# A graph layer on one core: three engines take another order in a period, and the vector sums move to another PSUM bank

## The chip, the cores and the metric

The kernel runs on one core of a Trainium2 chip. The metric is the device time of one execution in microseconds (us); the median of several executions is compared before and after.

## The reference

A message-passing layer over 12,500 nodes and 412,500 edges, sorted by destination. For each edge two small networks (10 to 16 to 512, and 10 to 16 to 384) make the weights of the edge's own little matrices, and the features of its two end nodes (8 scalars and 8 vectors each) go through them:

```
w  = relu(emb @ fc1_w1 / sqrt(10)) @ fc1_w2 / 4        # Wss, Wvv, Wsv, Wvs: 16 x 8 each
s_t = a1 * (s1 . Wss + vdot1 . Wvv)                    # vdot1: v1 along the edge's direction r
v_t = a1 * ((s1 . Wsv) r + v1 . Wvs)
w2 = relu(emb @ fc2_w1 / sqrt(10)) @ fc2_w2 / 4        # Ass, Avv, Bss, Bvv, Csv, Cvs: 8 x 8 each
scal, gates = from s_t and (v_t along r);  vecs = (s_t . Csv) r + v_t . Cvs
edge_out = [tanh(scal), vecs * tanh(gates)] * edge_weight
out = layernorm(x + segment_sum(edge_out, dst))
```

## The kernel before

A tile is 1024 edges, 8 on each of 128 partitions; there are 403 tiles, and one period of the kernel's main loop brings each of several tiles one stage further. At a period of tile i, called `two`, the tile i+2 is `zero`, i+1 is `one`, i-1 is `three` and i-2 is `four`. Each engine has its own list of steps for a period, written out by hand, and runs it in that order; between engines stand semaphores, one count a tile. A wait in the code (`wait_ge`) holds the instruction behind it, and with it everything later on that engine.

The stages of one tile:

- `hidden` (TensorE) makes the hidden layers, ScalarE and GpSimd split them into bf16 parts, a DMA turns them. `dst_rows_made` brings the destination nodes' rows by a one-hot matrix that ScalarE makes (`row_shifts`, `off_rows`, `hot_rows`); GpSimd gathers the source nodes' rows.
- `fill(a, kind, ring)` (TensorE, 8 matmuls) writes 128 columns of an edge's weights for 1024 edges into one of the two halves of `pw` in PSUM. Kinds 0 to 3 belong to the first network, 4 to 6 to the second. A fill waits until VectorE has read what was in its half.
- VectorE multiplies each fill with the features: `vector_products` (kind 0, L1181 and L1185), `scalar_products` (1, L1192), `cross_products` (2, L1200), `dot_products` (3, L1208), `gate_products` (4 and 5, L1223), `out_products_vector` and `out_products_scalar` (6, L1233 and L1240).
- The products are summed over the inputs by TensorE, as transposes that accumulate in PSUM (`added`, L913): `vector_sums` (4 transposes, then 20 in `vector_sums_rest`), `scalar_sums` (16), `gate_sums` (16), `out_sums` (16). ScalarE copies each sum to SBUF (`vector_sums_out`, `scalar_sums_out`, `gate_sums_out`, `out_sums_out`), and TensorE turns it back (`vector_sums_turned`, `scalar_sums_turned`, `four_sums_turned`).
- VectorE puts the vectors together: `cross_sum` (L1216) makes `sv`, `vt_first` (L1254) multiplies it with the direction, `vt_second` (L1260) adds the turned vector sums `vs`, `vt_dot_first` (L1266) and `vt_dot_second` (L1270) take the part along the direction, which goes into `M` beside the scalar sums that ScalarE's `scalar_sums_back` copies there. `gate_products` reads `M`, `out_products_vector` reads `VT`.
- For `four`: `four_sums_back` (ScalarE: tanh and a copy), `q_first`, `q_second` and `messages_vector` (VectorE), `messages_scalar` (GpSimd), `scatter` on TensorE (one-hot matmuls into a window) and `scatter` on VectorE (adds the window to the accumulator, at a place that `first`, a value loaded at L1382, gives).

PSUM bank `p1` holds the turned vector sums `vs` and scalar sums `st_ps`, the turned out sums and gates, and the scatter window; bank `p3` holds what VectorE alone uses (`r_near`, the directions, and `q_near`). Where two engines use one bank, waits keep them apart, whichever columns they touch: that is why `vector_sums_turned` waits for `th_out`, `osum_out` and `vt_done`, and why `scatter` and `scalar_sums_turned` wait for `vt_done`.

VectorE's order in a period is: vector products, scalar products, cross products, `q_first`, dot products, `q_second`, `bring_directions` (L1249), `cross_sum`, `messages_vector`, first gate product, `vt_first`, second gate product, load of `first`, `vt_second`, out products (vector), `vt_dot_first`, out products (scalar), `scatter`, `vt_dot_second`.

The program counts the first and last few periods out one by one and loops over pairs of periods in between. Another branch of the code (`is_general`) is for edges that spread too far and isn't taken here.

Of the kernel before, what the change touches and what calls it, by code (L numbers as in the profile page):

```python
# [6 lines left out]
G = 8  # L7
# [3 lines left out]
C = 8  # L11
# [20 lines left out]
def build_gnn_layer(nc, x, src, dst, emb_t, vec, weight, fc1_w1, fc1_w2, fc2_w1, fc2_w2, out):  # L32
    N = x.shape[0]
# [41 lines left out]
    with ExitStack() as ctx:  # L75
# [105 lines left out]
        vs_ps = p1[:, 0:3 * G * C]  # L181
        vs = vs_ps.rearrange("p (k t w) -> p k t w", k=3, t=G)
        r_near = p3[:, 0:2 * 3 * G].rearrange("p (a t k) -> p a t k", a=2, k=3)
        q_near = p3[:, 2 * 3 * G:2 * 3 * G + 3 * G * C].rearrange("p (k t w) -> p k t w", k=3, t=G)
        st_ps = p1[:, 3 * G * C:4 * G * C]
# [480 lines left out]
        def _(act):  # L666
# [142 lines left out]
            def program(is_general):  # L809
                def body(at, i):  # L810
# [17 lines left out]
                    if three_on is not None:  # L828
                        emb_first(three_on)
                    if turning is not None:  # L830
                        row_shifts(turning)
                        off_rows(turning)
                    if four is not None:
                        out_sums_out(four)
                    if turning is not None:
                        hot_rows(turning)
# [11 lines left out]
                    if two is not None:  # L848
                        vector_sums_out(two)
                    if two is not None:  # L850
                        scalar_sums_out(two)
# [6 lines left out]
                    if two is not None:  # L858
                        scalar_sums_back(two)
# [12 lines left out]
        def _(pe):  # L872
# [63 lines left out]
            def vector_sums_turned(a):  # L936

                pe.wait_ge(vs_t_out, a.n(1, 1))
                wait(pe, th_out, a.n(1, -1))
                wait(pe, osum_out, a.n(1, -1))  # L940
                wait(pe, vt_done, a.n())
                nc.tensor.transpose(vs_ps[:, 0:P], vs_t[:, 0, :], identity[:, :])
                nc.tensor.matmul(vs_ps[:, P:P + P // 2], vs_t[:, 1, :], halves[:, :], start=True, stop=True
                                 ).then_inc(vs_back, 1)
# [10 lines left out]
            def scalar_sums_turned(a, before):  # L955
                pe.wait_ge(st_t_out, a.n(1, 1))
                pe.wait_ge(vt_done, a.n(1, 1))
                if before is not None:
                    pe.wait_ge(acc_done, before)
                nc.tensor.matmul(st_ps, st_t[:, :], halves[:, :], start=True, stop=True).then_inc(st_back, 1)  # L960
# [22 lines left out]
            def four_sums_turned(a, windows, more):  # L983
# [4 lines left out]
                pe.wait_ge(vt_done, a.upto(1, 2))  # L988
# [13 lines left out]
            def scatter(a, beside, is_general):  # L1002
# [3 lines left out]
                if beside is not None:  # L1006
                    pe.wait_ge(vt_done, beside.n(1, 1))
# [11 lines left out]
            def program(is_general):  # L1019
                windows, more = (NW, 1) if is_general else (1, 0)  # L1020

                def body(at, i):
                    zero, one, two, three, four = (stage(at, by, i) for by in (2, 1, 0, -1, -2))
                    if four is not None:
                        out_sums(four)
                    if zero is not None:
                        hidden(zero, is_general)
# [24 lines left out]
                    if two is not None:  # L1052
                        vector_sums_turned(two)
                        scalar_sums(two)
# [9 lines left out]
                    if four is not None:  # L1064
                        scatter(four, two, is_general)
                    if three is not None:
                        gate_sums(three, two)
                    if one is not None:
                        if three is not None:
                            pe.wait_ge(po_done, three.n(2, 2))  # L1070
                        elif two is not None:
                            pe.wait_ge(pc_done, two.n(1, 1))
                        fill(one, 1, 1 - at.par)
                    if two is not None:
                        scalar_sums_turned(two, None if four is None else four.n(windows, windows + more))
# [18 lines left out]
        def _(dve):  # L1094
# [156 lines left out]
            def vt_first(a):  # L1251
                dve.wait_ge(r_moved, a.n(1, 1))
                dve.wait_ge(sv_done, a.n(1, 1))
                nc.vector.tensor_tensor(VT[:, a.par, :, :, :], sv[:, :, :].unsqueeze(1).broadcast_to([P, 3, G, C]),  # L1254
# [95 lines left out]
            def program(is_general):  # L1350
                def body(at, i):
# [5 lines left out]
                    if two is not None:  # L1357
                        vector_products(two, ring)
                        scalar_products(two, ring)
                    if i == 0:  # L1360
# [16 lines left out]
                    if two is not None:  # L1377
                        vt_first(two)
                    if three is not None:
                        gate_products(three, 1, ring)  # L1380
                    if four is not None and not is_general:
                        first = nc.vector.value_load(base_i[0:1, bass.ds(four.index(), 1)], min_val=0, max_val=N - 1)  # L1382
                    if two is not None:
                        vt_second(two)
                    if three is not None:
                        out_products_vector(three, ring)
                    if two is not None:
                        vt_dot_first(two)
                    if three is not None:
                        out_products_scalar(three, ring)  # L1390
# [5 lines left out]
                    if three is not None and not is_general and three.is_last():  # L1396
                        one_hot(three)
                    if two is not None:
                        vt_dot_second(two)
# [70 lines left out]
```

## Time and profile before

| | |
|---|---|
| median of 3 runs | 6136.4 us (6133.59 to 6136.49) |
| the profiled execution, its own time | 6133.25 us |
| its span, first to last instruction | 6131.4 us |
| VectorE busy | 5934.3 us (97%) |
| TensorE busy (matmuls) | 5654.5 us (92%) |
| GpSimd busy | 5017.6 us (82%) |
| ScalarE busy | 4016.2 us (66%) |

Busy time is the union of the recorded durations of an engine's instructions. A recorded duration ends when the result is written; the next instruction of the engine can start before that. DVE is VectorE, PE TensorE's matmuls, PEld its weight loads, ACT ScalarE, POOL GpSimd; DVEq is VectorE's instruction queue, in which waits, loads of registers and branches run. L1254 is line 1254.

### The profile page before, as it was taken

What the parts mean: (1) busy time and instruction counts of PE and PEld (TensorE: products, weight loads), DVE (VectorE), ACT (ScalarE), POOL (GpSimd) and SP (SyncE); (2) the same over time, 40 slices, a digit from 0 to 9 for tenths busy, and PEclk for the clock granted to TensorE, in tenths of its full rate; (3) what the DMA queues carried; (4) which work ended last, traced back from release to release, by engine and by line L of the source; (5) the groups of instructions that cost most, each with busy time, mean ns of one, the idle gap of its engine ahead of it and who ended that gap; (6) DMA issues with size and microseconds to landing.
All of it is one profiled execution on the core that took longest, in us unless ns stands there. A gap on an engine that the chain in (4) does not pass through costs nothing.

```text
span 6131.4 us, 217175 instructions
## 1 busy us (share of the span) xinstructions
PE 5654.5 (92%) x67802; PEld 5486.5 (89%) x67802; DVE 5934.3 (97%) x7731; ACT 4016.2 (66%) x12090; POOL 5017.6 (82%) x6869
## 2 busy tenths in 40 slices
PE   0799999999999999999999999999999999999993
PEld 0699999999999999999999999999999999999993
DVE  4899999999999999999999999999999999999994
ACT  0566666666666666666666666666666666666661
POOL 1788888888888888888888888888888888888880
PEclk9999999999999999999999999999999999999996
DMA  4444444444444444444444444444444444444440
GB/s 90 82 97 93 96 96 93 96 93 96 97 92 96 94 94 97 93 96 94 95 97 93 96 96 93 97 93 96 95 94 96 93 96 97 92 96 93 96 94 17
DMA packets 1625996, 566.60 MB, mean 92 GB/s; under 512 B 1490408, under 2 KB 1574344, under 8 KB 1625543
## 3 DMA queue, kind: packets, MB, share of 16 engines
q1 hardware_dynamic: 1522789, 513.10, 39.7%
q0 software_dynamic: 103168, 53.03, 6.9%
q8 instruction: 18, 0.29, 0.0%
q14 instruction: 21, 0.17, 0.0%
HBM read 300.54 MB, written 5.61 MB: 50 GB/s over the span
## 4 chain that ended last, share of the span: by engine, by line
DVE 30%; issue 30%; PE 25%; POOL 6%; DVEq 4%; SPq 2%; DMA 0%; ACT 0%; POOLq 0%; ACTq 0%
PE p L913 11%; PE pw L908 7%; DVE prods L1223 6%; DVE prods L1185 5%; PE p L999 5%; POOL nodes L602 3%; DVE prods L1192 3%; DVE prods L1181 3%; DVE prods L1200 3%; DVEq L1382 2%; DVE p L1282 2%; DVE p L1277 2%; DVE vtr L1266 2%; DVE VT L1254 2%; SPq L430 1%
## 5 line engine op out<-in xcount | busy, mean ns | idle before, releaser
L602 POOL DMA_INDIRECT nodes<-x_rows,idx x3224 | 3114.5, 966 | 567.6 <-issue 512.3
L913 PE MATMUL p<-identity,prods 128*128 128x128 f32 x29016 | 3530.3, 274 | 0.7 <-ACT gates_t L763 0.7
L913 PEld LDWEIGHTS p<-identity,prods 128*128 128x128 f32 x29016 | 3198.1, 143 | 23.1 <-issue 1.1
L908 PE MATMUL pw<-w_stack,hid_t 128*128 128x128 bf16 x22568 | 1662.4, 220 | 185.4 <-DVE prods L1223 136.6
L908 PEld LDWEIGHTS pw<-w_stack,hid_t 128*128 128x128 bf16 x22568 | 1398.9, 98 | 268.9 <-DVE prods L1223 186.7
L1223 DVE TENSOR_TENSOR prods<-pw,M 128x1024 f32<-128x1024 f32 x806 | 967.3, 1200 | 0.2 <-PE pw L908 0.2
L1181 DVE TENSOR_TENSOR prods<-pw,V 128x2048 f32<-128x2048 f32 x403 | 914.5, 2269 | 13.2 <-PE pw L908 13.2
L792 ACT ACTIVATE off_hot<-node_iota,off_base 128x42 f32<-128x42 f32 x3216 | 752.5, 317 | 13.0
L751 ACT ACTIVATE st_t<-p 128x128 f32<-128x128 f32 x403 | 111.8, 277 | 946.6 <-PE p L913 946.6
L1233 DVE TENSOR_TENSOR prods<-pw,VT 128x1536 f32<-128x1536 f32 x403 | 701.4, 1740 | 0.1
L1208 DVE TENSOR_TENSOR prods<-pw,S 128x1024 f32<-128x1024 f32 x403 | 485.7, 1205 | 0.5 <-PE pw L908 0.5
L1200 DVE TENSOR_TENSOR prods<-pw,S 128x1024 f32<-128x1024 f32 x403 | 484.4, 1202 | 0.0
L1192 DVE TENSOR_TENSOR prods<-pw,S 128x1024 f32<-128x1024 f32 x403 | 484.5, 1202 | 0.0
L1185 DVE TENSOR_TENSOR prods<-pw,V 128x1024 f32<-128x1024 f32 x403 | 484.4, 1202 | 0.0
L1216 DVE TENSOR_REDUCE sv<-prods 128x64 f32<-128x1024 f32 x403 | 482.5, 1197 | 0.0
L689 ACT ACTIVATE off_row<-dstb,row_shift 126x1024 bf16<-126x1024 int32 x403 | 464.0, 1151 | 13.2
L695 ACT ACTIVATE hot_t<-off_row 126x1024 bf16<-126x1024 bf16 x403 | 421.3, 1045 | 0.1
L885 PE MATMUL ph<-w_stack,emb_stack 96*128 96x32 bf16 x3224 | 248.6, 209 | 165.0 <-DMA emb_stack<-emb_parts 165.0
L885 PEld LDWEIGHTS ph<-w_stack,emb_stack 96*128 96x128 bf16 x3224 | 251.9, 163 | 165.5 <-DMA emb_stack<-emb_parts 165.5
L763 ACT ACTIVATE gates_t<-p 128x128 f32<-128x128 f32 x403 | 111.8, 278 | 393.1 <-PE p L913 393.1
L734 ACT ACTIVATE hid_parts<-hid 128x768 bf16<-128x768 f32 x403 | 340.1, 844 | 39.3 <-ACT hid L720 32.5
L561 POOL TENSOR_TENSOR vr<-V,r 128x384 f32<-128x384 f32 x403 | 351.7, 873 | 7.9 <-issue 0.7
(129 smaller groups left out, 7651.7 us busy)
## 6 DMA issues: line engine op xcount, KB each, us to landing
dstb<-in_dst SPq DMA_DIRECT2D x403, 504.0 KB
nodes<-x_rows,idx POOLq DMA_INDIRECT x3224
emb_stack<-emb_parts SPq DMA_DIRECT2D x2418, 20.0 KB
emb<-in_emb_t SPq DMA_DIRECT2D x403, 40.0 KB
hid_t<-hid_parts SPq DMA_TRANSPOSE x806
idx<-in_src SPq DMA_DIRECT2D x403, 4.0 KB
xw<-x SPq DMA_DIRECT2D x403, 7.9 KB
vecs<-in_vec SPq DMA_DIRECT2D x403, 12.0 KB
```

The source lines that it names most:

```text
L602: nc.gpsimd.indirect_dma_start(nodes[:, p, t, side, :], None, x_rows, bass.IndirectOffsetOnAxis(ap=idx[:, p, side, t:t + 1], axis=0)).then ...
L792: nc.scalar.activation(off_hot[:, t, :], node_iota[:, :], ACT.Square, bias=off_base[:, t:t + 1]).then_inc(off_hot_done, 1)
L885: mm = nc.tensor.matmul(hid_ps[:, t, :], emb_stack[:, p, t:SUPER:G], w1_stack[:, :], start=True, stop=True)
L908: mm = nc.tensor.matmul(pw[:, slot, t, :], hid_t[:, layer, a.par, t, :], w2_stack[:, lo:lo + W], start=True, stop=True)
L913: return nc.tensor.matmul(out, column, identity[:, :], start=first, stop=last, is_transpose=True)
L1181: nc.vector.tensor_tensor(prod_v01.rearrange("p u k t w -> p k t u w"), wts.unsqueeze(1).broadcast_to([P, 2, G, 2 * C, C]), V[:, p, 0:2, : ...
L1185: nc.vector.tensor_tensor(prod_v2.rearrange("p u t w -> p t u w"), wts, V[:, p, 2, :, :].unsqueeze(3).broadcast_to([P, G, 2 * C, C]), ALU. ...
L1192: nc.vector.tensor_tensor(prod_s[:, :, 0, :, :].rearrange("p u t w -> p t u w"), weights(a, 1, ring).rearrange("p t (u w) -> p t u w", w=C ...
L1200: nc.vector.tensor_tensor(prod_c, weights(a, 2, ring).rearrange("p t (w u) -> p t w u", w=C), S[:, a.par, :, 0:2 * C].unsqueeze(2).broadca ...
L1208: nc.vector.tensor_tensor(prod_s[:, :, 1, :, :].rearrange("p u t w -> p t u w"), weights(a, 3, ring).rearrange("p t (u w) -> p t u w", w=C ...
L1223: nc.vector.tensor_tensor(prod_g[:, :, half, :, :].rearrange("p u t w -> p t u w"), weights(a, 4 + half, ring).rearrange("p t (u w) -> p t ...
L1233: nc.vector.tensor_tensor(prod_o[:, :, 0:3, :, :].rearrange("p u k t w -> p k t u w"), wts.unsqueeze(1).broadcast_to([P, 3, G, C, C]), VT[ ...
```

## The change

TensorE: a tile's second fill (kind 1) moves from the end of the period before to a place behind `out_sums`; `scalar_sums_turned` moves to the next period (for `three`), behind that fill; `vector_sums_turned` moves from ahead of `scalar_sums` to behind `scatter`, and `scatter` moves up to behind `scalar_sums`. ScalarE: `out_sums_out` and `scalar_sums_back` (now for `three`) come ahead of `row_shifts`, and `hot_rows` moves behind `vector_sums_out`. VectorE: `vt_dot_first` and `vt_dot_second` move to the next period, on either side of the scalar products; the load of `first` moves between the gate products; `scatter`, then `vt_first` and `vt_second` one behind the other, come behind the second gate product. `vs` moves to bank `p3`, `st_ps` to other columns of `p1`. The waits change with it: `vector_sums_turned` waits for `r_moved`, `msg_done` of two tiles before and `vtr_done`; `vt_first` waits for `vs_back`; four waits on `vt_done` go.

```diff
-        vs_ps = p1[:, 0:3 * G * C]
+        vs_ps = p3[:, 0:3 * G * C]
-        r_near = p3[:, 0:2 * 3 * G].rearrange("p (a t k) -> p a t k", a=2, k=3)
-        q_near = p3[:, 2 * 3 * G:2 * 3 * G + 3 * G * C].rearrange("p (k t w) -> p k t w", k=3, t=G)
-        st_ps = p1[:, 3 * G * C:4 * G * C]
+        q_near = p3[:, 3 * G * C:6 * G * C].rearrange("p (k t w) -> p k t w", k=3, t=G)
+        r_near = p3[:, 6 * G * C:6 * G * C + 6 * G].rearrange("p (a t k) -> p a t k", a=2, k=3)
+        st_ps = p1[:, 7 * G * C:8 * G * C]
...
                     if three_on is not None:
                         emb_first(three_on)
+                    if four is not None:
+                        out_sums_out(four)
+                    if three is not None:
+                        scalar_sums_back(three)
                     if turning is not None:
                         row_shifts(turning)
                         off_rows(turning)
-                    if four is not None:
-                        out_sums_out(four)
-                    if turning is not None:
-                        hot_rows(turning)
...
                     if two is not None:
                         vector_sums_out(two)
+                    if turning is not None:
+                        hot_rows(turning)
                     if two is not None:
                         scalar_sums_out(two)
...
-                    if two is not None:
-                        scalar_sums_back(two)
...
             def vector_sums_turned(a):
                 pe.wait_ge(vs_t_out, a.n(1, 1))
-                wait(pe, th_out, a.n(1, -1))
-                wait(pe, osum_out, a.n(1, -1))
-                wait(pe, vt_done, a.n())
+                pe.wait_ge(r_moved, a.n(1, 1))
+                wait(pe, msg_done, a.n(2, -2))
+                wait(pe, vtr_done, a.n())
...
             def scalar_sums_turned(a, before):
                 pe.wait_ge(st_t_out, a.n(1, 1))
-                pe.wait_ge(vt_done, a.n(1, 1))
...
-                pe.wait_ge(vt_done, a.upto(1, 2))
...
-            def scatter(a, beside, is_general):
+            def scatter(a, is_general):
...
-                if beside is not None:
-                    pe.wait_ge(vt_done, beside.n(1, 1))
...
                     if four is not None:
                         out_sums(four)
+                    if two is not None:
+                        if four is not None:
+                            pe.wait_ge(po_done, four.n(2, 2))
+                        elif three is not None:
+                            pe.wait_ge(pc_done, three.n(1, 1))
+                        fill(two, 1, at.par)
+                    if three is not None:
+                        scalar_sums_turned(three, None if five is None else five.n(windows, windows + more))
                     if zero is not None:
                         hidden(zero, is_general)
...
                     if two is not None:
+                        scalar_sums(two)
+                    if four is not None:
+                        scatter(four, is_general)
+                    if two is not None:
                         vector_sums_turned(two)
-                        scalar_sums(two)
...
-                    if four is not None:
-                        scatter(four, two, is_general)
                     if three is not None:
                         gate_sums(three, two)
-                    if one is not None:
-                        if three is not None:
-                            pe.wait_ge(po_done, three.n(2, 2))
-                        elif two is not None:
-                            pe.wait_ge(pc_done, two.n(1, 1))
-                        fill(one, 1, 1 - at.par)
-                    if two is not None:
-                        scalar_sums_turned(two, None if four is None else four.n(windows, windows + more))
...
             def vt_first(a):
                 dve.wait_ge(r_moved, a.n(1, 1))
                 dve.wait_ge(sv_done, a.n(1, 1))
+                dve.wait_ge(vs_back, a.n(1, 1))
...
                         vector_products(two, ring)
+                    if three is not None:
+                        vt_dot_first(three)
+                    if two is not None:
                         scalar_products(two, ring)
+                    if three is not None:
+                        vt_dot_second(three)
...
                         gate_products(three, 0, ring)
-                    if two is not None:
-                        vt_first(two)
+                    if four is not None and not is_general:
+                        first = nc.vector.value_load(base_i[0:1, bass.ds(four.index(), 1)], min_val=0, max_val=N - 1)
                     if three is not None:
                         gate_products(three, 1, ring)
...
                             scatter(four, first)
-                    if three is not None and not is_general and three.is_last():
-                        one_hot(three)
                     if two is not None:
-                        vt_dot_second(two)
+                        vt_first(two)
+                        vt_second(two)
+                    if three is not None:
+                        out_products_vector(three, ring)
+                        out_products_scalar(three, ring)
+                        if not is_general and three.is_last():
+                            one_hot(three)
```

## Rows read from the trace of the kernel before

**Rows 1.** Windows, one long stretch: length, busy PE, PEld, DVE, ACT, POOL, granted clock:

```profile
232.96:5998.75 5765.79, 5577.51 (x67025) 5413.61 (x67024) 5765.79 (x7583) 3958.59 (x11960) 4945.87 (x6770) 1.00 0.48 95
```

**Rows 2.** VectorE's timeline over one period: start us, duration us, instruction:

```profile
3007.48 2.27 DVE L1181 TENSOR_TENSOR prods<-pw,V 128x2048 f32<-128x2048 f32 x1
...
3010.81 1.20 DVE L1192 TENSOR_TENSOR prods<-pw,S 128x1024 f32<-128x1024 f32 x1
...
3017.36 0.33 DVE L1254 TENSOR_TENSOR VT<-sv,p 128x192 f32<-128x192 f32 x1
3017.62 1.21 DVE L1223 TENSOR_TENSOR prods<-pw,M 128x1024 f32<-128x1024 f32 x1
3018.76 0.33 DVE L1260 TENSOR_TENSOR VT<-VT,p 128x192 f32<-128x192 f32 x1
...
3021.55 0.18 DVE L1293 TENSOR_TENSOR acc<-acc,p 32x42 f32 x1
3021.65 0.35 DVE L1270 TENSOR_REDUCE M<-vtr 128x64 f32<-128x192 f32 x1
3021.93 2.27 DVE L1181 TENSOR_TENSOR prods<-pw,V 128x2048 f32<-128x2048 f32 x1
```

**Rows 3.** VectorE's timeline in the first iteration:

```profile
194.94 1.21 DVE L1216 TENSOR_REDUCE sv<-prods 128x64 f32<-128x1024 f32 x1
196.25 0.35 DVE L1254 TENSOR_TENSOR VT<-sv,p 128x192 f32<-128x192 f32 x1
199.85 0.35 DVE L1260 TENSOR_TENSOR VT<-VT,p 128x192 f32<-128x192 f32 x1 [3.25 <-PE p L943]
200.24 0.35 DVE L1266 TENSOR_TENSOR vtr<-VT,p 128x192 f32<-128x192 f32 x1
```

**Rows 4.** Two lines' view: semaphore instructions in VectorE's queue, durations in ns:

```profile
L1253 DVEq EVENT_SEMAPHORE  x403: 21/21/21, 196.2 to 6007.3; - x135
L1259 DVEq EVENT_SEMAPHORE  x403: 21/21/21, 196.6 to 6009.0; - x135
```

**Rows 5.** The chain that ended last, same period: VectorE's queue, start us, us:

```profile
3016.43 0.30 DVEq L1382
```

**Rows 6.** TensorE's timeline in the same period, weight loads and one matmul group:

```profile
3012.06 0.54 PEld L908 LDWEIGHTS pw<-w_stack,hid_t 128*128 128x128 bf16 x8
3012.56 2.17 PEld L913 LDWEIGHTS p<-identity,prods 128*128 128x128 f32 x20
3014.70 0.99 PEld L908 LDWEIGHTS pw<-w_stack,hid_t 128*128 128x128 bf16 x16
3015.72 0.14 PEld L942 LDWEIGHTS p<-identity,vs_t 128*128 128x128 f32 x1
...
3015.89 0.33 PE L943 MATMUL p<-halves,vs_t 128*128 128x64 f32 x2
3015.95 1.79 PEld L913 LDWEIGHTS p<-identity,prods 128*128 128x128 f32 x16
3017.70 0.54 PEld L908 LDWEIGHTS pw<-w_stack,hid_t 128*128 128x128 bf16 x8
3018.88 0.45 PEld L908 LDWEIGHTS pw<-w_stack,hid_t 128*128 128x128 bf16 x8 [0.64 <-DVE prods L1223]
3019.43 0.67 PEld L999 LDWEIGHTS p<-hot,msg 128*32 128x32 f32 x16
3020.16 1.73 PEld L913 LDWEIGHTS p<-identity,prods 128*128 128x128 f32 x16
```

**Rows 7.** Waits of ScalarE: total us, times, longest us:

```profile
ACT hid_parts L740 <- POOL hid_rest L591: 20.0, 33, 2.7
```

**Rows 8.** Timeline of VectorE and ScalarE in one of the late periods:

```profile
3195.30 2.27 DVE L1181 TENSOR_TENSOR prods<-pw,V 128x2048 f32<-128x2048 f32 x1
...
3203.67 0.37 ACT L746 ACTIVATE vs_t<-p 128x256 f32<-128x256 f32 x1
```

**Rows 9.** The page's groups: busy us, mean ns, idle us before and its releaser:

```profile
L751 ACT ACTIVATE st_t<-p 128x128 f32<-128x128 f32 x403 | 111.8, 277 | 946.6 <-PE p L913 946.6
```

More of the change, by code:

```diff
@@ L1022, in body @@
                 def body(at, i):
-                    zero, one, two, three, four = (stage(at, by, i) for by in (2, 1, 0, -1, -2))
+                    zero, one, two, three, four, five = (stage(at, by, i) for by in (2, 1, 0, -1, -2, -3))
                     if four is not None:
                         out_sums(four)
+                    if two is not None:
[6 more added lines that the diff above has]
+                        scalar_sums_turned(three, None if five is None else five.n(windows, windows + more))
                     if zero is not None:
@@ L1376, in body @@
                         gate_products(three, 0, ring)
-                    if two is not None:
-                        vt_first(two)
+                    if four is not None and not is_general:
+                        first = nc.vector.value_load(base_i[0:1, bass.ds(four.index(), 1)], min_val=0, max_val=N - 1)
                     if three is not None:
                         gate_products(three, 1, ring)
[L1381 to L1390, printed above, removed]
                     if four is not None:
```

## The prediction

> **What bounds the kernel now.** I read the busy times of a long stretch first, then VectorE's instructions over one period, then TensorE's over the same period, then the few places at the start and the end where VectorE does wait. The long stretch holds 399 periods between the start and the drain: 5765.79 us, and VectorE is busy in all 5765.79 of them; TensorE is busy 5577.51, ScalarE 3958.59, GpSimd 4945.87, and TensorE's granted clock is 1.00 throughout [rows 1]. A period is 14.45 us (5765.79 / 399, and the distance of the two starts of L1181 [rows 2]), and VectorE sets it alone.
>
> The reader should check that "busy" is not hidden waiting. In one period VectorE's instructions start in an unbroken row, the first of the period at 3007.48 and the first of the next at 3021.93 [rows 2]. Each recorded end lies about 0.07 us behind the next start: L1254 starts at 3017.36, is recorded for 0.33 us, and the next instruction starts 0.26 us after it [rows 2]. So the cost of an instruction is the distance between starts, 0.26 us for a 192-element one, and the last 0.07 us of its record overlap with the next. An order in which nothing is removed can therefore gain nothing in these periods. It can only keep the row unbroken or break it.
>
> **The change, VectorE.** Its 20 instructions in a period stay the same in kind and size; the question is which neighbours now depend on each other. Now `vt_first` (L1254) and `vt_second` (L1260) have the second `gate_products` (1.14 us) between them [rows 2]. After the change they are neighbours, and `vt_second` adds into what `vt_first` has just written, with a wait on `vt_part`. The overlap of 0.07 us is then lost, and the wake-up is added. The cover is gone, and nothing else stands in its place.
>
> No row shows this pair as neighbours. Two kinds of rows come near it. In the first iteration L1260 (199.85, 0.35 us) is followed by L1266, which needs it, at 200.24: 0.39 us from start to start and 0.04 us from recorded end to start [rows 3]. In the same iteration L1216 (194.94, 1.21 us) is followed by L1254, which needs it, at 196.25, that is 0.10 us after the recorded end [rows 3]. The difference is where the wait sits. For L1254 the wait on `sv_done` (L1253) is an instruction of its own in VectorE's queue, and so is the wait on `vt_part` ahead of `vt_second` (L1259); both have 403 records [rows 4]. For L1266 the wait has no record of its own. The new pair goes through L1259, so I take the 0.10. The pair then costs 0.33 + 0.10 from start to start in place of 0.26: 0.17 us more. The lower bound is 0.33 + 0.04 - 0.26 = 0.11, the upper one 0.35 + 0.10 - 0.26 = 0.19 (the longer record is that of the first iteration [rows 3]). There are 403 tiles: 403 x 0.17 = 68.5 us, with bounds of 44 and 77.
>
> The Trainium skill (VectorE: DVE Perf Modes, section "The DRAIN you can't avoid") reports a chain of copies that took the same time with a semaphore after each as with one after the last, and says that the semaphore "costs nothing extra". By that rule the pair would cost nothing and the time would stay; it is a rival below, and the rows of this trace, 0.39 us against 0.26, speak against it.
>
> The other moves on VectorE have something between a result and its reader, as now: `vt_dot_first` and `vt_dot_second` have the scalar products between them (1.1 us), the two q steps keep the dot products. The load of `first` moves between the two gate products. Its record of 0.30 us at 3016.43 lies in VectorE's queue beside the first gate product [rows 5], and so it will again; without that cover it costs its 0.30. I cost these moves at nothing.
>
> **The change, TensorE.** `vector_sums_turned` moves from ahead of `scalar_sums` to behind `scatter`, and `vt_first` now waits for it. So the question is whether it ends in time. From VectorE's scalar products to `vt_first` lie, in the new order, the row from L1192 to L1254 (3010.81 to 3017.36, 6.55 us), `vt_dot_second` (0.28), the second gate product (1.14) and `scatter` (0.10) [rows 2]: 8.07 us. The scalar products start 3.59 us into the period (3.33 from L1181 to L1192, and `vt_dot_first` at 0.26), their record is 1.20 us long [rows 2], and its end releases the fourth fill (`pss_done`). So TensorE has 6.87 us from there.
>
> Its work in that stretch, from the starts of the weight loads [rows 6]: wake-up 0.05 (the load at 3018.88 against the end of L1223 at 3017.62 + 1.21 [rows 2]), fill 0.50 (3012.06 to 3012.56), 20 transposes 2.14, two fills 0.99, scalar sums 1.75 (3015.95 to 3017.70), scatter 0.73, the turn 0.50 to its recorded end (3015.72 to 3015.89 + 0.33), and 0.10 for VectorE's wake-up, since the wait on `vs_back` can sit in the queue like that of L1253. Sum 6.76, so 0.11 us are left. The scatter sums, for which VectorE's `scatter` waits, end half a microsecond before it. TensorE also has to be at the fourth fill in time. By the same rows its period now begins with the out sums (1.75 after a wake-up near 0.1), the second fill 0.50, the turn of the scalar sums near 0.2, hidden and destination rows near 0.5 each, the third fill 0.50, the four turns near 0.3 and four transposes 0.44: 4.8 us, against 3.59 + 1.20 + 0.05 = 4.84 where the scalar products release it. That holds, barely. The second fill ends near 2.6 us, 1 us ahead of its reader.
>
> The scalar sums also wait for ScalarE's copy `vs_t`. Now TensorE takes it at 3015.72, 8.24 us into the period [rows 6]; in the new order the chain ahead of it starts 0.1 to 0.15 later (one more fill ahead of the four turns), so 8.39, and TensorE is there at 4.84 + 0.50 + 2.14 + 0.99 = 8.47. Good in most periods. But 33 times ScalarE waits for GpSimd's `hid_rest` ahead of it [rows 7], and in such a period (it starts at 3195.30) `vs_t` ends at 3203.67 + 0.37, that is 8.74 us in [rows 8]. There the scalar sums start at 8.80, 0.33 late; 0.11 of that is slack and 0.22 reaches VectorE: 33 x 0.22 = 7 us. Now it costs nothing, since its reader `vt_second` starts only 11.28 us in (3018.76) [rows 2].
>
> **The change, ScalarE and the rest.** `hot_rows` moves behind `vector_sums_out`, into the time in which ScalarE waits for the scalar sums, 946.6 / 403 = 2.35 us a period [rows 9]; its reader on TensorE comes a period later. If that room were gone, it would sit on the path of the scalar sums. `scalar_sums_back` moves to the next period's start, and its reader, the first gate product, starts 9.3 us into that. Both at nothing. The DMA issues, GpSimd's order and SyncE's order stay; vs in p3 changes no instruction, only which waits are needed.
>
> **Sum.** 68.5 + 7 = 75 us. The first and last iterations gain and lose a few tenths each. The profiled execution took 6133.25 us, so 6208; the median shown is 3.15 us above that execution, so 6211.
>
> **Rivals.**
> 1. *The turn of the vector sums is late in every period.* Only 0.11 us separate it from `vt_first`. Its four waits, two of which may be queue instructions of 0.10 us like L1253's, would bring it 0.1 us over, and a late start of the fourth fill as much again: 0.1 to 0.2 us x 403 = 40 to 80 us on top, 6250 to 6290. For it speaks how thin the margin is; against it that TensorE's queue is filled ahead while the 16 scalar sums run.
> 2. *The lower bound holds.* The wake-up is 0.04 as at L1266 [rows 3], against which stands the record of L1259, and GpSimd's late periods are taken up by the longer period: 44 us, 6180.
> 3. *Not slower: the pair costs nothing.* `vt_second` starts 0.26 us after `vt_first`, as neighbours without a wait do [rows 2], although it waits for it. Then VectorE's row stays unbroken and the time is 6136, within 0.2%. It decides if the pair's distance is under 0.29 us (0.03 x 403 = 12 us, 0.2%). Each row with such neighbours says 0.39 or more [rows 3]. The section of the skill quoted above would have it so.
> 4. *Faster.* There is no idle VectorE time to take away in 5765.79 us [rows 1]; I see no mechanism.
> 5. *Something larger.* Another order can close a loop over ScalarE and GpSimd that I took as open, at 0.4 us a period or more: 6300 and above. The sums above find no such loop, and TensorE's spare time (0.64 us ahead of the fill at 3018.88 [rows 6]) speaks against it.
>
> **How the numbers follow.** Forecast 0.60, with a range of its own of 6195 to 6235; rival 1 0.19, rival 2 0.12, rival 3 0.04, rival 4 0.01, rival 5 0.04. The predicted time is 6211. The range from 6176 to 6268 takes in the lower bound of the pair, and the upper one (77) with the 7 us of late periods and the first half of rival 1: 0.60 + 0.12 + about half of 0.19, some 0.8. 0.2% (12 us) is about what a measurement of this kernel can tell from no change. Faster by more than that 0.01 (rival 4), within it 0.05 (rival 3 and a little for a cheaper pair), slower 0.94.
>
> **What would show it.** Right: a period of 14.6 us; L1260's successor pair at 0.43 us from start to start; about 0.1 us of VectorE idle ahead of `vt_second` put down to nothing outside; TensorE waiting at the out sums for VectorE, some 0.8 us a period, and hardly at the last fill. Wrong: idle time ahead of `vt_first` put down to the turn of the vector sums in most periods (rival 1), or a pair at 0.26 us (rival 3). What would make the prediction wrong is above all the margin of 0.11 us, a difference of sums that each have an error of some hundredths.

## The result and the profile after

The changed kernel takes 6227.94 us (median of 8; 6224.89 to 6230.87), the kernel before beside it 6135.47 us: a ratio of 1.0151, 95% interval 1.014 to 1.0162, or 92.5 us more. The profiled execution took 6227.58 us, with a span of 6225.7 us. Line numbers shift: `vt_first` is now L1253, `vt_second` L1259, `out_products_vector` L1231, the first instruction of a period L1179.

The same long stretch in windows: length, busy PE, PEld, DVE, ACT, POOL, granted clock.

```profile
232.96:5998.75 5765.79, 5494.16 (x65966) 5250.21 (x65963) 5717.71 (x7460) 3934.82 (x11782) 4887.96 (x6677) 1.00 0.47 93
```

VectorE was busy in all of it [rows 1] and is now idle for 48.08 us, with fewer instructions done, at the same clock. Where the row breaks is seen in VectorE's timeline (start us, duration us). The first three lines are the end of one period, the next five the whole of an ordinary one, the last three stand in one where GpSimd is late.

```profile
3081.62 0.18 DVE L1292 TENSOR_TENSOR acc<-acc,p 32x42 f32 x1
3081.75 0.35 DVE L1253 TENSOR_TENSOR VT<-sv,p 128x192 f32<-128x192 f32 x1
3082.21 0.35 DVE L1259 TENSOR_TENSOR VT<-VT,p 128x192 f32<-128x192 f32 x1
...
3084.74 2.28 DVE L1179 TENSOR_TENSOR prods<-pw,V 128x2048 f32<-128x2048 f32 x1
...
3096.30 0.18 DVE L1292 TENSOR_TENSOR acc<-acc,p 32x42 f32 x1
3096.40 0.33 DVE L1253 TENSOR_TENSOR VT<-sv,p 128x192 f32<-128x192 f32 x1
3096.84 0.36 DVE L1259 TENSOR_TENSOR VT<-VT,p 128x192 f32<-128x192 f32 x1
...
3099.38 2.28 DVE L1179 TENSOR_TENSOR prods<-pw,V 128x2048 f32<-128x2048 f32 x1
...
3257.59 0.19 DVE L1292 TENSOR_TENSOR acc<-acc,p 32x42 f32 x1
3258.02 0.35 DVE L1253 TENSOR_TENSOR VT<-sv,p 128x192 f32<-128x192 f32 x1 [0.24 <-issue]
3258.48 0.35 DVE L1259 TENSOR_TENSOR VT<-VT,p 128x192 f32<-128x192 f32 x1
```

In the ordinary period the pair stands 0.44 us apart (3096.40 to 3096.84) where a neighbour had 0.26 [rows 2]: the first record ends at 3096.73 and the second starts 0.1 us behind it. No idle time is printed for a gap that short; it shows only between starts. In the first period `vt_first` starts 0.13 us behind `scatter` instead of 0.10 and the pair takes 0.46; in the late one 0.43 us go by ahead of `vt_first`.

Over 350 periods, from start to start, there are three kinds: 175 ordinary ones of 14.630 us, every second one; 150 of 14.684, the ones between; and 25 late ones of 15.056, each in the place of one of 14.684. The mean period is 14.683 us against 14.451, and 0.233 x 403 = 94 us is the whole change (spans: 6225.7 against 6131.4). By place, in the mean: from `vt_first` to `vt_second` 0.261 became 0.449, from there to the next instruction 0.262 became 0.272, from `scatter` to the instruction behind it, now `vt_first`, 0.105 became 0.142; the rest moves by under 0.005 each.

Waits of the changed kernel: total us, times, longest us.

```profile
PE p L913 <- DVE prods L1238: 271.0, 403, 1.1
PE pw L908 <- DVE prods L1221: 0.3, 1, 0.3
DVE VT L1253 <- issue: 7.1, 29, 0.2
```

The semaphore instructions ahead of `vt_first` and `vt_second` in VectorE's queue, as in [rows 4], durations in ns:

```profile
L1252 DVEq EVENT_SEMAPHORE  x403: 49/50/50, 203.5 to 6106.0; - x135
L1258 DVEq EVENT_SEMAPHORE  x403: 21/21/21, 204.0 to 6106.6; - x135
```

TensorE has its slack at the out sums, 271.0 / 403 = 0.67 us a period, and none at the last fill, where the kernel before waited 0.64 in the period shown [rows 6]. `vt_first` has a printed idle time ahead of it 29 times; the pair's wait is its own record in the queue, as it was [rows 4]. `vt_first` has one wait more than before, and the record of its queue is 50 ns long instead of 21.

Why `vt_first` is late is seen on TensorE, where the recorded end of the turn (L943) counts. TensorE's out sums, the weight loads of its scalar sums (PEld) and its turn, and ScalarE's `vs_t` (L746), in three periods: a slower one that starts at 3070.07, the ordinary one of 3084.74, and a late one of 3245.95.

```profile
3070.28 1.96 PE L913 MATMUL p<-identity,prods 128*128 128x128 f32 x16 [0.73 <-DVE prods L1238]
...
3078.01 0.37 ACT L746 ACTIVATE vs_t<-p 128x256 f32<-128x256 f32 x1
3078.49 1.73 PEld L913 LDWEIGHTS p<-identity,prods 128*128 128x128 f32 x16
...
3081.28 0.33 PE L943 MATMUL p<-halves,vs_t 128*128 128x64 f32 x2
...
3084.88 1.97 PE L913 MATMUL p<-identity,prods 128*128 128x128 f32 x16 [0.62 <-DVE prods L1238]
...
3092.60 0.37 ACT L746 ACTIVATE vs_t<-p 128x256 f32<-128x256 f32 x1
3093.09 1.73 PEld L913 LDWEIGHTS p<-identity,prods 128*128 128x128 f32 x16
...
3095.89 0.33 PE L943 MATMUL p<-halves,vs_t 128*128 128x64 f32 x2
...
3253.74 0.63 ACT L740 ACTIVATE hid_parts<-hid_rest 128x512 bf16<-128x512 f32 x1 [0.31 <-POOL hid_rest L591]
3254.28 0.37 ACT L746 ACTIVATE vs_t<-p 128x256 f32<-128x256 f32 x1
3254.79 1.94 PE L913 MATMUL p<-identity,prods 128*128 128x128 f32 x16 [0.27 <-ACT vs_t L746]
3257.55 0.33 PE L943 MATMUL p<-halves,vs_t 128*128 128x64 f32 x2
```

The out sums start 0.21 us into the slower period and 0.14 into the ordinary one, and the turn ends 11.54 and 11.48 us in (11.551 and 11.477 in the mean). `vt_first` never starts less than 0.135 us behind that end in 350 periods. It could start at 11.653, behind `scatter`; in the slower period 11.551 + 0.137 = 11.688 is later.

TensorE does not carry the late out sums to the turn by itself: the load of the fourth fill starts 4.86 us into both kinds of period. ScalarE does. In the slower periods `vs_t` ends 8.31 us in, and the first load of the scalar sums starts 0.112 to 0.113 us behind it each time, at 8.43. In the ordinary ones `vs_t` ends at 8.22, and the load starts at 8.35, behind the two fills without a break. ScalarE is 0.07 to 0.08 us later from its copy to `M` on, which waits for TensorE, and loses another 0.13 us ahead of `hid_parts` (L734); 0.095 us of it is left at `vs_t`. Both losses stand beside register instructions that the slower and the late periods have in the queue and the ordinary ones have not: on TensorE at the wait of the out sums (L975), on ScalarE ahead of L734, 197 times each, once for each pair of periods in the loop. PEldq is the queue in which TensorE's weight loads stand; the third line is an idle time of ScalarE.

```profile
L975 PEldq EVENT_SEMAPHORE  x206: 51/51/51, 220.2 to 6119.0; - x103
L975 PEldq FUSED_REGOPS  x197: 37/37/42, 250.8 to 6006.8; - x197
ACT hid_parts L734 <- ACT hid L720: 32.5, 197, 0.2
```

The first load of the out sums starts 0.086 us behind the start of that register instruction, 0.208 us into the period, and at 0.135 where there is none. No run takes these instructions away.

In the late period GpSimd's `hid_rest` holds ScalarE as well: `vs_t` ends 8.69 us in, the scalar sums start at 8.80, and the turn ends at 11.924.

### The profile page after: what moved, and what is told of

Same layout as the page of the kernel before. It is cut to its first block, busy times and chain, and to the rows that moved or that the text cites. A ratio compares the mean times of both kernels' runs of the same rounds, so it can differ in the third digit from the quotient of the medians.

```text
span 6225.7 us, 216773 instructions
## 1 busy us (share of the span) xinstructions
PE 5659.7 (91%) x67802; PEld 5407.2 (87%) x67802; DVE 5978.6 (96%) x7731; ACT 4051.2 (65%) x12090; POOL 5027.6 (81%) x6869
## 4 chain that ended last, share of the span: by engine, by line
DVE 54%; issue 34%; DVEq 7%; SPq 2%; PE 2%; DMA 0%; POOL 0%; ACT 0%; ACTq 0%; POOLq 0%
DVE prods L1179 14%; DVE prods L1221 12%; DVE prods L1183 7%; DVE prods L1238 4%; DVEq L1382 4%; DVE M L1269 2%; DVE p L1281 2%; DVE p L1276 2%; DVE VT L1253 2%; DVE vtr L1265 2%; DVE prods L1231 1%; DVEq L334 1%; SPq L430 1%; DVE acc L1292 1%; DVE prods L1198 1%
## 5 line engine op out<-in xcount | busy, mean ns | idle before, releaser
L913 PE MATMUL p<-identity,prods 128*128 128x128 f32 x29016 | 3534.6, 274 | 301.0 <-DVE prods L1238 271.0
L913 PEld LDWEIGHTS p<-identity,prods 128*128 128x128 f32 x29016 | 3160.1, 141 | 404.9 <-ACT gates_t L763 187.5
L908 PE MATMUL pw<-w_stack,hid_t 128*128 128x128 bf16 x22568 | 1594.6, 219 | 7.5 <-DMA hid_t<-hid_parts 6.0
L1221 DVE TENSOR_TENSOR prods<-pw,M 128x1024 f32<-128x1024 f32 x806 | 942.0, 1210 | 1.7 <-PE pw L908 1.7
L1179 DVE TENSOR_TENSOR prods<-pw,V 128x2048 f32<-128x2048 f32 x403 | 919.1, 2281 | 11.0 <-PE pw L908 11.0
L1231 DVE TENSOR_TENSOR prods<-pw,VT 128x1536 f32<-128x1536 f32 x403 | 705.5, 1751 | 0.0
L768 ACT ACTIVATE osum_t<-p 128x256 f32<-128x256 f32 x403 | 154.9, 384 | 824.7 <-PE p L913 824.7
L1190 DVE TENSOR_TENSOR prods<-pw,S 128x1024 f32<-128x1024 f32 x403 | 490.6, 1217 | 0.0
L1206 DVE TENSOR_TENSOR prods<-pw,S 128x1024 f32<-128x1024 f32 x403 | 490.4, 1217 | 0.0
L1198 DVE TENSOR_TENSOR prods<-pw,S 128x1024 f32<-128x1024 f32 x403 | 488.9, 1213 | 0.0
L549 POOL TENSOR_TENSOR msg<-th,late 128x128 f32<-128x128 f32 x403 | 165.0, 409 | 292.1 <-ACT th L773 162.5
L734 ACT ACTIVATE hid_parts<-hid 128x768 bf16<-128x768 f32 x403 | 340.4, 845 | 39.1 <-ACT hid L720 32.5
```

Source lines behind the costliest of these rows:

```text
L908: mm = nc.tensor.matmul(pw[:, slot, t, :], hid_t[:, layer, a.par, t, :], w2_stack[:, lo:lo + W], start=True, stop=True)
L913: return nc.tensor.matmul(out, column, identity[:, :], start=first, stop=last, is_transpose=True)
L1179: nc.vector.tensor_tensor(prod_v01.rearrange("p u k t w -> p k t u w"), wts.unsqueeze(1).broadcast_to([P, 2, G, 2 * C, C]), V[:, p, 0:2, : ...
L1190: nc.vector.tensor_tensor(prod_s[:, :, 0, :, :].rearrange("p u t w -> p t u w"), weights(a, 1, ring).rearrange("p t (u w) -> p t u w", w=C ...
L1198: nc.vector.tensor_tensor(prod_c, weights(a, 2, ring).rearrange("p t (w u) -> p t w u", w=C), S[:, a.par, :, 0:2 * C].unsqueeze(2).broadca ...
L1206: nc.vector.tensor_tensor(prod_s[:, :, 1, :, :].rearrange("p u t w -> p t u w"), weights(a, 3, ring).rearrange("p t (u w) -> p t u w", w=C ...
```

## Experiments

The differences below are against the median of the kernel before on the same chip, 6133.83 us (runs 1 to 4), 6134.8 (5 to 8) and 6134.22 (9 to 11). Distances are means over some 350 periods, from start to start. The edits are shown without the `if` lines around the calls.

**1. The pair apart.** The changed kernel with `vt_second` behind `out_products_vector`.

```diff
 vt_first(two)
-vt_second(two)
 out_products_vector(three, ring)
+vt_second(two)
```

> The changed kernel with vt_second moved behind the vector out products, so that vt_first and vt_second are no longer neighbours; nothing else. Theory (the neighbours cost about 0.19 us a period, 0.10 of it wake-up, 0.08 lost overlap): 403 x 0.19 = 76 us go, 6228 to about 6152, and the late turn of the vector sums stays (every second period some 0.05 us longer, every fourteenth some 0.4). Rival (VectorE really waits for TensorE's turn, the pair is only where it shows): nothing goes, 6228.

6182.44 us, 1.0078 (1.0065 to 1.0092), 48.6 us more than before: between the two. The pair is gone (`vt_second` 0.261 from its neighbour), yet from `vt_first` to the out products 0.307 us go by in ordinary periods and 0.347 in the others. Timeline of TensorE and VectorE in this kernel, one ordinary period, and a fill of 8 matmuls by itself:

```profile
3013.71 0.33 PE L943 MATMUL p<-halves,vs_t 128*128 128x64 f32 x2
3013.88 1.06 PE L908 MATMUL pw<-w_stack,hid_t 128*128 128x128 bf16 x16
3014.22 0.34 DVE L1253 TENSOR_TENSOR VT<-sv,p 128x192 f32<-128x192 f32 x1
3014.53 1.76 DVE L1231 TENSOR_TENSOR prods<-pw,VT 128x1536 f32<-128x1536 f32 x1
...
3019.08 0.61 PE L908 MATMUL pw<-w_stack,hid_t 128*128 128x128 bf16 x8
```

The out products read the first of the two fills that follow the turn: 3013.88 + 0.61 = 3014.49, and they start at 3014.53. The 8th matmul's recorded end lies 0.038 us ahead of that start in the median of ordinary and of other periods alike. So once the pair is out of the way, the fill behind the turn ends last. In the changed kernel it ends 0.42 us or more ahead of its reader, and the pair hides it: the prices of the pair and of the late turn do not add up.

**2. The turn ahead of the scatter sums on TensorE**, the pair left as it is.

```diff
 scalar_sums(two)
-scatter(four, is_general)
 vector_sums_turned(two)
+scatter(four, is_general)
```

> The changed kernel with TensorE's vector_sums_turned ahead of scatter instead of behind it, so that it ends about 0.7 us earlier and scatter's sums 0.2 us later; the neighbours on VectorE stay. Theory: only the late periods go, 172 or so x 0.05 + 29 x 0.4 = 20 us, 6208, and the odd and even periods become equal. Rival (the turn is what VectorE waits for in all periods): 6228 - 92, that is 6136. Second rival (scatter's sums, 0.2 us later, become the wait): 6228 or more.

6288.98 us, 1.0252 (1.0238 to 1.0266). The expected 6208 failed, and the second rival came: the pair keeps its 0.45 to 0.46 us; the scatter sums, now last on TensorE, have taken the turn's place as the wait of VectorE:

```profile
DVE acc L1292 <- PE p L997: 42.3, 166, 1.0
```

**3. Both edits of 1 and 2.**

> Both: vt_second behind the vector out products and vector_sums_turned ahead of scatter. Theory: the two losses add up to the whole, so VectorE's row is unbroken again at 14.45 us a period and the time is that of the kernel before, 6132 to 6138. Rival (something third was lost, such as the change of bank or the split of vt_dot): it stays above 6145.

6205.61 us, 1.0115 (1.0099 to 1.013): the expectation of the time of before failed. `vt_second` is at 0.261, but from the second gate product to `scatter` 1.23 us go by in ordinary periods in place of 1.13, and 1.34 in the others. The two readers of TensorE's last stretch both stand too early on VectorE, and exchanging them only moves the wait. Part of it isn't explained: in 1 and in the changed kernel VectorE's queue passes the wait 0.042 us after the recorded end of the scatter sums, in 2 and 3 in many periods 0.28 to 0.46 us after it. Why is open.

**4. One wait fewer.** The changed kernel without `vt_second`'s wait on `vs_back`, which `vt_first` has already waited for.

```diff
 def vt_second(a):
-    dve.wait_ge(vs_back, a.n(1, 1))
     dve.wait_ge(vt_part, a.n(1, 1))
```

> The changed kernel without the second wait for vs_back in vt_second (vt_first has waited for it already), so that its wait for vt_part is the only one and is carried by the instruction itself, not by an instruction of its own in the queue. Theory (0.07 of the wake-up of 0.10 us is the queue's): the pair comes to 0.37 us from start to start, 403 x 0.07 = 28 us go, 6200. Rival (where the wait sits doesn't matter): 6228.

6202.57 us, 1.0112 (1.0097 to 1.0128), 68.7 us more than before where the changed kernel has 92.5, close to what was expected. The line of `vt_second` has no semaphore instruction any more; one of the slower periods:

```profile
3011.63 0.35 DVE L1253 TENSOR_TENSOR VT<-sv,p 128x192 f32<-128x192 f32 x1
3012.02 0.35 DVE L1258 TENSOR_TENSOR VT<-VT,p 128x192 f32<-128x192 f32 x1
```

The gap behind `vt_first`'s record is 0.035 us instead of 0.105, and the pair stands 0.370 apart in ordinary periods. The two rates of the prediction, 0.04 and 0.10, are both real; who carries the wait decides between them.

**5. The pair alone.** The kernel before with `vt_first` moved down.

```diff
 gate_products(three, 0, ring)
-vt_first(two)
 gate_products(three, 1, ring)
 first = nc.vector.value_load(...)
+vt_first(two)
 vt_second(two)
```

> The kernel before, with vt_first moved down to stand directly ahead of vt_second; nothing else changes. My theory: the price of the pair alone, with the turned vector sums on time, is the distance from vt_first to vt_second going from 0.26 to 0.44 us, so 0.18 us in each of 403 periods: 73 us more than the kernel before, about 6207 us (6200 to 6215). Rival (a dependent neighbour costs nothing beyond what every instruction pays): 6134 us. Second rival (vt_second's wait is cheap and most of what the change cost came from the late turn): 6150 to 6170 us.

6205.34 us, 1.0114 (1.0099 to 1.013), 70.5 us more.

```profile
3011.00 0.33 DVE L1254 TENSOR_TENSOR VT<-sv,p 128x192 f32<-128x192 f32 x1
3011.43 0.35 DVE L1260 TENSOR_TENSOR VT<-VT,p 128x192 f32<-128x192 f32 x1
```

The pair takes 0.436 us in every period and the period is 14.6325 us. So 70.5 of the 92.5 us are the pair, and the other 22 the late turn on top of it, with the 0.02 us that the pair itself takes longer where `vt_first` has waited.

**6 and 7. Another pair.** The kernel before, with a wait of `scalar_products` for the end of its neighbour `vector_products`, named first (6) and last (7).

```diff
 def scalar_products(a, ring):
+    dve.wait_ge(pv_done, a.n(2, 2))        # 6
     dve.wait_ge(filled[1], a.n(1, 1))
     wait(dve, st_sum, a.n())
+    dve.wait_ge(pv_done, a.n(2, 2))        # 7
```

> The kernel before, in which another instruction, the scalar products, also waits for the end of the instruction directly ahead of it on VectorE, this wait named first so that the instruction carries it itself. Nothing else changes. My theory: a wait for the neighbour carried by the instruction costs what it cost in the run with one wait, 0.370 - 0.261 = 0.109 us per period, 0.109 x 403 = 44 us: about 6178 us (6170 to 6186). Rival (it costs nothing): 6134 us. Rival (it costs the same as in a queue instruction of its own): about 6207 us.

> As the run before it, with the same wait named last, so that it becomes a queue instruction of its own ahead of the scalar products. My theory: 0.178 to 0.188 us per period as in the changed kernel, 72 to 76 us in all: about 6208 us (6198 to 6215). Rival (only the dependence counts and not who carries the wait): the same time as the run before it. Rival (nothing): 6134 us.

6180.14 us, 1.0074 (1.006 to 1.0088), and 6181.85 us, 1.0075 (1.0061 to 1.0088): 45 and 47 us. The first is as expected, the second isn't, and the trace says why: in the 394 periods of the loop no semaphore instruction of these lines stands in the queue, so there the edit of 7 did not make one. The kernel of 7:

```profile
3003.37 1.20 DVE L1185 TENSOR_TENSOR prods<-pw,V 128x1024 f32<-128x1024 f32 x1
3004.61 1.23 DVE L1193 TENSOR_TENSOR prods<-pw,S 128x1024 f32<-128x1024 f32 x1
```

The distance is 1.236 us instead of 1.131, the gap behind the record 0.035. A wait for the neighbour costs 0.105 us here too, with operands that have nothing to do with each other. Outside the loop, for the first four tiles and the last five, the edit of 7 did make one:

```profile
L1192 DVEq EVENT_SEMAPHORE  x9: 21/50/50, 171.9 to 6049.5; - x9
```

In these nine tiles the distance is 1.316 to 1.345 us, where run 6 has 1.235 to 1.249. The gap is 0.102 us in the first tile, whose record is 21 ns long, and 0.132 to 0.134 in the others with 50 ns; in run 6 it is 0.035 in all. So here too a wait costs more when it stands in the queue. The Trainium skill (VectorE: DVE Perf Modes, section "The DRAIN you can't avoid") has a chain of copies in which the semaphore "costs nothing extra"; runs 4 to 7 do not agree, with 0.105 to 0.175 us for each such wait, and for this kernel the measurement decides.

**8. No room for the turn.** The changed kernel with `hot_rows` back ahead of `four_sums_back` on ScalarE, where the kernel before has it.

> The changed kernel, with ScalarE's hot rows moved back ahead of its four evictions, where the kernel before has them; the rest of the change stays. Theory: the chain from the evictions to the turned vector sums has no room left in the changed kernel (vt_first starts 0 to 0.1 us behind its cover), so the 0.95 us of the hot rows push the turn and vt_first by 0.7 to 0.9 us in every period: 0.7 to 0.9 x 403 = 280 to 360 us, about 6510 to 6590 us. Rival (ScalarE idles ahead of those evictions, so the hot rows fill idle time): 6228 us.

6582.93 us, 1.0731 (1.0716 to 1.0746), 355 us more than the changed kernel. TensorE waits for `vs_t`, and `vt_first` starts 0.135 to 0.138 us behind the turn in every period:

```profile
3000.20 1.94 PE L912 MATMUL p<-identity,prods 128*128 128x128 f32 x16 [0.88 <-ACT vs_t L746]
3002.97 0.33 PE L942 MATMUL p<-halves,vs_t 128*128 128x64 f32 x2
3003.01 0.19 DVE L1291 TENSOR_TENSOR acc<-acc,p 32x42 f32 x1 [0.46 <-issue]
3003.44 0.35 DVE L1252 TENSOR_TENSOR VT<-sv,p 128x192 f32<-128x192 f32 x1 [0.24 <-issue]
```

So the move of `hot_rows` is what made the turn's new place possible: the room in ScalarE's chain is under 0.1 us. `hot_rows` takes 0.96 us from start to start here, and the turn ends 0.88 us later in the period than in an ordinary one of the changed kernel.

**9 and 10. Who carries the wait for the turn.** `vt_first`'s wait on `vs_back` named first, in the kernel of 1 (9) and in that of 4 (10).

```diff
 def vt_first(a):
+    dve.wait_ge(vs_back, a.n(1, 1))
     dve.wait_ge(r_moved, a.n(1, 1))
     dve.wait_ge(sv_done, a.n(1, 1))
-    dve.wait_ge(vs_back, a.n(1, 1))
```

> The run with the pair apart (vt_second behind the out products, 6182 us), with vt_first's wait for the turned sums named first among its three waits, so that the instruction itself carries it and no queue instruction ahead of it holds VectorE's queue. Theory: what that run lost on the way from vt_first to the next instruction (307 ns in odd and 347 ns in even periods instead of 261) came from the held queue; it goes, and 0.046 x 201 + 0.086 x 172 = 24 us with it: about 6158 us (6150 to 6166). Rival: whoever carries the wait, the instructions behind it come just as late: 6182 us.

> The run with one wait (vt_second without its second wait for the turned sums, 6202.6 us), with vt_first's wait for the turned sums named first as well. Theory: vt_first then starts about 0.05 us earlier where the turn is what it waits for, in the 172 even and 29 late periods, 0.05 x 201 = 10 us: about 6193 us (6188 to 6198). Rival: the dependent neighbour swallows it, 6203 us.

Run 9: 6179.88 us, 1.0073 (1.006 to 1.0087). The theory of a held queue fell: `vt_first` starts earlier, and the out products start 0.04 us behind their fill as before.

```profile
3014.22 1.06 PE L908 MATMUL pw<-w_stack,hid_t 128*128 128x128 bf16 x16
3014.57 0.34 DVE L1253 TENSOR_TENSOR VT<-sv,p 128x192 f32<-128x192 f32 x1
3014.87 1.76 DVE L1231 TENSOR_TENSOR prods<-pw,VT 128x1536 f32<-128x1536 f32 x1
```

Run 10: 6188.77 us, 1.009 (1.0075 to 1.0106), as expected. The least distance from the turn's recorded end to `vt_first` falls from 0.136 to 0.037 us, and with it the lateness of the periods in between (14.569 us against 14.561 of ordinary ones). It is 54.6 us over the kernel before: one wait dropped and one named first give back 38 of the 92.5 us.

**11. One instruction less.** The kernel before, with the copy of the directions done by ScalarE, behind `vector_sums_out`.

```diff
 # ScalarE
 vector_sums_out(two)
+bring_directions(two, four)    # waits for r_done, vtr_done, and msg_done of four
 # VectorE
-bring_directions(two)
 cross_sum(two)
```

> The kernel before, in which ScalarE and not VectorE copies the directions into PSUM, after it has evicted the turned-to-be vector sums and VectorE's messages have been read; VectorE issues one instruction less in a period, nothing else changes. Theory (VectorE's unbroken row sets the period): the copy took 0.085 us from start to start, 0.085 x 403 = 34 us, about 6101 us (6098 to 6106). Rival (TensorE, which is busy 14.06 of 14.45 us, sets it together with VectorE): 6115 to 6135 us. Rival (ScalarE's copy comes too late and vt_first waits for it): above 6135 us.

6103.72 us, 0.995 (0.9936 to 0.9963): 30.5 us less than the kernel before, and the fastest here. The copy lies in ScalarE's idle time, between VectorE's messages and `vt_first`:

```profile
3003.30 0.41 DVE L1291 TENSOR_TENSOR msg<-p,msg 128x192 f32<-128x192 f32 x1
3003.82 0.19 ACT L753 ACTIVATE p<-r 128x24 f32<-128x24 f32 x1 [0.71 <-DVE msg L1291]
3004.71 0.33 DVE L1258 TENSOR_TENSOR VT<-sv,p 128x192 f32<-128x192 f32 x1
```

The period is 14.378 us, 0.073 less; 0.085 was the price of the copy on VectorE. The rest is lost in the late periods alone: 28 of 383, every fourteenth, in which the out products come 0.18 us late. The last matmul of their fill ends 0.037 us ahead of them there, and 0.445 us or more in all others; TensorE is late because it waited for `vs_t`, behind GpSimd's `hid_rest`:

```profile
PE p L950 <- ACT vs_t L746: 35.0, 30, 20.4
```

## Why the prediction came out as it did

- *What bounds the kernel.* Shown from both sides: 0.18 us more in VectorE's row cost 70.5 us (run 5), 0.085 less gave 30.5 (run 11).
- *The pair.* The mechanism was right, and the size close. The prediction's 0.17 us, 68.5 us in all, is what run 5 measured, 70.5. In the changed kernel it is 0.188 plus 0.010 behind it, 80 us (0.198 x 403), above the upper bound of 77: where `vt_first` has waited itself, its own record is 0.353 instead of 0.335 us, and the successor's distance 0.272, which the sum left out. The choice of 0.10 over 0.04 for the wake-up rested on the wait's own record [rows 4]; run 4 shows it was the right criterion.
- *The late turn.* This is the term that was mis-sized: 7 us forecast, some 17 measured (0.037 x 403 = 15 ahead of `vt_first`, 0.08 x 29 = 2 ahead of `scatter`). The margin of 0.11 us was 0.04 in ordinary periods: the turn ends at 11.477 where the sum has 11.45, and the wake-up is 0.137 and not 0.10, with 50 ns of waits in the queue where [rows 4] has 21. That 11.45 came so near is in part luck: TensorE starts the scalar sums at 8.35 where the sum has 8.47, and takes 1.90 us for them where it has 1.75. In every second period the margin was -0.03. The step that failed there is the one on `vs_t`, "good in most periods": the prediction took all periods as alike, and in every second one the scalar sums wait for `vs_t` until 8.43. The late periods were 29 and not 33; their scalar sums start at 8.80, as forecast, but that is 0.45 us behind the ordinary ones and not 0.33, since those start earlier than the sum had it.
- *Rival 1* did not come in its full form, though half of the periods had a late turn: 0.03 us each, not 0.1 to 0.2. Run 8 shows how it would have looked. *Rival 2* would have needed the wait carried by the instruction: runs 4 and 10, 6203 and 6189. *Rival 3*: run 5 excludes it. *Rivals 4 and 5* did not come.
- *Moves costed at nothing.* `vt_dot_first`, `vt_dot_second` and the load of `first` keep their distances within 0.02 us. The move of `hot_rows` was costed by the room behind it, which held; run 8 shows that it also had to leave its old place. TensorE waits where the prediction said, at the out sums, 0.67 us instead of 0.8.
- *What it didn't see:* the fill behind the turn is next in line (run 1). The terms of the sum were added as if independent; the pair's wait covers the fill, so taking the pair out alone gives back 44 us (92.5 - 48.6) and not 80.

## What to carry to other kernels

On an engine that is never idle, an order is worth what it does to neighbours: an instruction that waits for the one directly ahead of it costs 0.1 to 0.2 us here, and one independent instruction between them takes that away. A margin of a tenth of a microsecond between two engines is no margin unless it is worked out for each kind of period (here the two of a loop's pair, and the one in which GpSimd is late), and what ends second to last has to be priced as well. Where two waits stand ahead of an instruction on the path, take out the one that is implied, and name first the one that comes last; here that was worth 24 and 14 us (runs 4 and 10), and next to nothing, 3 us, where another wait ended last (run 9).

## What the runs showed of the hardware

VectorE's start behind the event it waits for: 0.037 us if the instruction carries the wait, 0.135 us if a semaphore instruction of its queue does (least distance from the turn's recorded end in 350 periods, run 10 and the changed kernel). Behind the recorded end of its own neighbour it is 0.035 us (runs 4, 6 and 7), 0.104 us with a semaphore instruction of 21 ns (run 5) and 0.133 us with one of 50 ns (eight tiles of run 7). Which of several waits the instruction carried was the one named first in `vt_first`; in `scalar_products` the order made no difference in the loop, and it did in the nine tiles outside it (runs 6 and 7). A register instruction at the wait of the out sums goes with a start on TensorE that is 0.07 us later (the changed kernel). An instruction that starts behind such a wait is recorded 0.01 to 0.02 us longer than in an unbroken row (1.225 against 1.20 us in runs 6 and 7), and the one behind it comes 0.010 us later.
